# Layer-0 vector instructions cut into pieces, receiver terms fetched four nodes at a time, and the update's weights loaded one stage earlier

### What is the reference?

```python
# layer 0, per edge (x0, x1: rows of a node table taken at src)
tpw = (silu(silu(silu(edge_rbf @ M1) @ M2) @ M3) @ M4).reshape(-1, 4, C)
m0e = tpw[:, 0]*x0*sh0[:, None] + tpw[:, 3]*einsum('ecx,ex->ec', x1, sh1)*inv3
m1e = tpw[:, 1][:, :, None]*x0[:, :, None]*sh1[:, None, :] + tpw[:, 2][:, :, None]*x1*sh0[:, None, None]
msg0 = segment_sum(m0e, rcv); msg1 = segment_sum(m1e, rcv)
# then per node: A0, A1 = msg @ W_lin; polynomials with Wc0, Wc1; @ WB; + h @ Wsc; norm over nodes

def gat_layer(h, src, dst, W, al, ar, b):      # called twice, W1 and W2
    feat = (h @ W).reshape(n, H, F)            # H = 4 heads
    el, er = sum(feat*al, -1), sum(feat*ar, -1)
    e = leaky_relu(el[src] + er[dst], 0.2)
    a = softmax of e over the edges of one dst
    out = segment_sum(feat[src]*a[:, :, None], dst) + b
    return elu(out)
```

### Which lines change?

It has three parts. In layer 0's edge stage the product `dots` is made by four instructions of two edge tiles each instead of one of eight, and the addition in `total` by two (two tiles and one) instead of one of three. For the second GAT layer the receiver terms of four consecutive nodes (16 numbers) are scattered by one index, to the position of the first edge of the four; the terms go to DRAM and come back with four nodes per partition before the scatter; and in the edge stage a segment of the receiver terms is loaded per gathered segment, spread by 16 short scans, masked by the node's number within its four and summed. The new table is zero-filled in layer 0's edge stage. The update's 22 weight loads stand in the stitch.

```diff
@@ layer0_edges: sync
+                        if k == 3:
+                            eng.dma_start(blank[i, :, :], q.zeros[:, :]).then_inc(s_zq, 16)
@@ layer0_edges: vector
                 def total(i, k):
                     eng.wait_ge(s_use.sem, s_use.at(i, k))
-                    m = msg[:, k % 4, 0:BOTH, :, :]
-                    eng.tensor_tensor(m, m, tmp[:, k % 4, 0:BOTH, :, :], ALU.add).then_inc(s_msg.sem, 1)
+                    for t in range(0, BOTH, PIECE):
+                        two = slice(t, min(t + PIECE, BOTH))
+                        m = msg[:, k % 4, two, :, :]
+                        ins = eng.tensor_tensor(m, m, tmp[:, k % 4, two, :, :], ALU.add)
+                    ins.then_inc(s_msg.sem, 1)
...
-                            k1 = own(eng.tensor_tensor(dots[:, :, :, :], gb[:, g, :, 1:4, :], bc(sh[:, g, :, 1:4], 3, [P, 8, 3, C]), ALU.mult))
+                            for t in range(0, 8, PIECE):
+                                two = slice(t, t + PIECE)
+                                ins = eng.tensor_tensor(dots[:, two, :, :], gb[:, g, two, 1:4, :], bc(sh[:, g, two, 1:4], 3, [P, PIECE, 3, C]), ALU.mult)
+                            k1 = own(ins)
@@ stitch: sync (and the same lines leave layer0_update)
+                eng.wait_ge(s_wz, 1)
+                for h in range(2):
+                    for n in range(2):
+                        eng.dma_start(wl[half(h), n, :], a[f"L0_gnn_W_lin{n}"]).then_inc(s_w, 16)
...
+                eng.wait_ge(s_w, 16 * 22)
@@ gat_output(n=1): sync
+                    def again(g):
+                        eng.wait_ge(s_er[g % 2], 16 * times(g, 2))
+                        m = held_by(g)
+                        eng.dma_start(erq[0:m, g, :], by_quad(g)).then_inc(s_erq[g % 2], 16)
@@ gat_output(n=1): gpsimd
                 def scatter(g):
-                    eng.wait_ge(s_f, g + 1)
-                    for i, t in enumerate(tiles_of(g)):
-                        eng.indirect_dma_start(out=q.er_start, out_offset=col(q.first_idx, t), in_=f[g % F][:, i, FR:GR],
-                                               in_offset=None, bounds_check=EP - 1, oob_is_err=False).then_inc(s_sc[g % F], 16)
+                    m = held_by(g)
+                    eng.wait_ge(s_erq[g % 2], 16 * times(g, 2))
+                    eng.indirect_dma_start(out=q.er_quads, out_offset=bass.IndirectOffsetOnAxis(ap=quad_first[0:m, g:g + 1], axis=0), in_=erq[0:m, g, :],
+                                           in_offset=None, bounds_check=EP - 1, oob_is_err=False).then_inc(s_sc, 16)
@@ gat_edges(n=2): vector, at the head of each segment
+                    if quads_ and t0 == 0:
+                        eng.wait_ge(s_start[p].sem, placed)
+                        eng.nop(nofuse=True)
+                        for j in range(QN):
+                            for h in range(H):
+                                k_s = own(eng.tensor_tensor_scan(spread[:, j, h, :], alike[:, bass.ds(first, SBT)], starts[:, p, :, j * H + h], last[:, j, h:h + 1], ALU.mult, ALU.add))
+                        after(k_s)
+                        k_s = own(eng.tensor_copy(last[:, :, :].unsqueeze(3), spread[:, :, :, SBT - 1:SBT]))
+                        after(k_s)
+                        k_s = own(eng.tensor_tensor(spread[:, :, :, :], spread[:, :, :, :], bc(which[:, :, bass.ds(first, SBT)], 2, [P, QN, H, SBT]), ALU.mult))
+                        after(k_s)
+                        k_s = own(eng.tensor_reduce(now[:, :, :], spread[:, :, :, :].rearrange("p j h t -> p h t j"), X, ALU.add))
+                        after(k_s)
```

More of the change, by code:

```diff
@@ L33 @@
 SPARE = 4
+QN = 4
 BIG = 1.0e30
@@ L124, in program @@
         q.samep = sb(top, "samep", [P, CH])
-        q.chunk_node, q.chunk_at, q.chunk_head, q.chunk_fix = (sb(top, "chunk_" + n, [P, 1], I32) for n in ("node", "at", "head", "fix"))
+        q.chunk_node, q.chunk_at, q.chunk_head, q.chunk_fix, q.chunk_quad = (sb(top, "chunk_" + n, [P, 1], I32) for n in ("node", "at", "head", "fix", "quad"))
         q.chunk_link = sb(top, "chunk_link", [P, H])
@@ L134, in program @@
         q.stat = sb(top, "stat", [P, 4])
+        kept = top.enter_context(ExitStack())
+        q.wl = sb(kept, "wl", [P, 2, C])
+        q.wbd, q.wsd = (sb(kept, n, [P, 2, P]) for n in ("wbd", "wsd"))
+        q.wc, q.gmm = sb(kept, "wc", [P, 9]), sb(kept, "gmm", [P, 3])
         with ExitStack() as c:
@@ L154, in program @@
             layer0_norm_and_gat_nodes(nc, q)
+        kept.close()
         for n in (1, 2):
@@ L491, in node_edges @@
         cum, cut, cnt, beg, non = (sb(c, n, [P, P]) for n in ("cum_e", "cut_e", "cnt_e", "beg_e", "non_e"))
+        qc = sb(c, "qc", [P, P // QN])
+        qi = sb(c, "qi", [P, P // QN], I32)
         tr = pb(c, "tr", [P, 3, 512])[:, :, 0:P]
         line = lambda o: q.behind_d[o:o + P * P].rearrange("(t e) -> t e", e=P)
-        s_cut, s_cutT, s_cum, s_out, s_in, s_made, s_T = (q.sem("ne_" + n) for n in ("cut", "cutT", "cum", "out", "in", "made", "T"))
+        s_cut, s_cutT, s_cum, s_out, s_in, s_made, s_T, s_qi, s_qd = (q.sem("ne_" + n) for n in ("cut", "cutT", "cum", "out", "in", "made", "T", "qi", "qd"))
         dv = Count(q.sem("ne_dv"))
@@ L505, in _ @@
                 n = dv.up(eng.tensor_tensor(cnt[:, :], cum[:, :], beg[:, :], ALU.subtract))
+                k_q = dv.up(eng.tensor_tensor(qc[:, :], cum[:, QN - 1::QN], beg[:, 0::QN], ALU.subtract))
+                eng.wait_ge(dv.sem, k_q)
+                k_q = dv.up(eng.tensor_scalar(qc[:, :], qc[:, :], 0.0, SKIP, ALU.is_equal, ALU.mult))
+                eng.wait_ge(dv.sem, k_q)
+                eng.tensor_tensor(qi[:, :], qc[:, :], beg[:, 0::QN], ALU.add).then_inc(s_qi, 1)
                 eng.wait_ge(dv.sem, n)
@@ L537, in _ @@
                 eng.dma_start(beg[:, :], line(0)).then_inc(s_in, 16)
+                eng.wait_ge(s_qi, 1)
+                eng.dma_start(q.quad_d, qi[:, :]).then_inc(s_qd, 16)
+                eng.wait_ge(s_qd, 16)
 def layer0_edges(nc, q):
@@ L547, in layer0_edges @@
     K = 2 * B
+    PIECE = 2
     BOTH = 3
@@ L568, in layer0_edges @@
         po = pb(c, "po", [P, 4, D])
-        s_wz, s_w, s_m4, s_bh = (q.sem("l0_" + n) for n in ("wz", "w", "m4", "bh"))
+        s_wz, s_w, s_m4, s_bh, s_zq = (q.sem("l0_" + n) for n in ("wz", "w", "m4", "bh", "zq"))
+        blank = q.er_quads.rearrange("(p s r) c -> s p (r c)", p=P, r=SBT)
         s_at = [Signal(q.sem(f"at{m}"), inc=16, ahead=1) for m in range(2)]
@@ L866, in stitch @@
         s_tl, s_hd, s_fix, s_in, s_tev, s_out, s_fin = (q.sem("s0_" + n) for n in ("tl", "hd", "fix", "in", "tev", "out", "fin"))
+        s_wz, s_w = q.sem("up_wz"), q.sem("up_w")
+        wl, wbd, wsd, wc, gmm = q.wl, q.wbd, q.wsd, q.wc, q.gmm
+        half = lambda k: slice(k * C, (k + 1) * C)
+        a = q.a
         dv = Count(q.sem("s0_dv"))
@@ L878, in _ @@
                 eng.dma_start(tl[:, :, :], q.sums0.rearrange("(g p e) c -> p g e c", p=TP, e=P)[:, :, P - 1, :]).then_inc(s_tl, 16)
+                eng.wait_ge(s_wz, 1)
+                for h in range(2):
+                    for n in range(2):
+                        eng.dma_start(wl[half(h), n, :], a[f"L0_gnn_W_lin{n}"]).then_inc(s_w, 16)
+                        eng.dma_start(wbd[half(h), n, half(h)], a[f"L0_gnn_WB{n}"]).then_inc(s_w, 16)
+                        eng.dma_start(wsd[half(h), n, half(h)], a[f"L0_gnn_Wsc{n}"]).then_inc(s_w, 16)
+                    eng.dma_start(wc[half(h), 0:5], a["L0_gnn_Wc0"]).then_inc(s_w, 16)
+                    eng.dma_start(wc[half(h), 5:9], a["L0_gnn_Wc1"]).then_inc(s_w, 16)
+                    for k, n in enumerate(("gamma0", "beta0", "gamma1")):
+                        eng.dma_start(gmm[half(h), k:k + 1], a["L0_gnn_" + n].unsqueeze(1)).then_inc(s_w, 16)
+                eng.wait_ge(s_w, 16 * 22)
             @block.vector
@@ L882, in _ @@
                 eng.memset(cb[:, :, 0:1], 0.0)
+                eng.memset(wbd[:, :, :], 0.0)
+                eng.memset(wsd[:, :, :], 0.0).then_inc(s_wz, 1)
                 def carried(x, j):
@@ L1092, in layer0_update @@
     with ExitStack() as c:
-        wl = sb(c, "wl", [P, 2, C])
-        wbd, wsd = (sb(c, n, [P, 2, P]) for n in ("wbd", "wsd"))
-        wc, gmm = sb(c, "wc", [P, 9]), sb(c, "gmm", [P, 3])
+        wl, wbd, wsd, wc, gmm = q.wl, q.wbd, q.wsd, q.wc, q.gmm
         bst, ss = sb(c, "bst", [P, 2 * NQUAD, 6]), sb(c, "ss", [P, 2 * NQUAD])
@@ L1108, in layer0_update @@
         pO = pb(c, "pO", [P, 4, 2 * P])
-        s_wz, s_w, s_sw, s_stat = (q.sem("up_" + n) for n in ("wz", "w", "sw", "stat"))
+        s_sw, s_stat = (q.sem("up_" + n) for n in ("sw", "stat"))
         s_row, s_hs = ([q.sem(f"up_{n}{b}") for b in range(RB)] for n in ("row", "hs"))
@@ L1510, in gat_output @@
             rd = sb(c, "rd", [P, 2, 4, H])
+            erq = sb(c, "erq", [P, NQUAD, QN * H])
+            quad_first = sb(c, "quad_first", [P, NQUAD], I32)
+            held_by = lambda g: size(g) * P // QN
```

(76 more changed lines are left out.)

44 lines of the change are left out of this document (22 added, 22 removed).

### Where does the old version spend its time?

The page is one execution under the profiler, slowest core; times in us unless marked ns, Lnnn a source line. Parts: engine busy times, 40 slices in busy tenths (PEclk is TensorE's granted clock), DMA queues, the critical chain, the costliest instruction groups (busy, mean ns, idle before and its releaser), DMA issues. The chain is left out here.

```text
span 7341.8 us, 62295 instructions
## 1 busy us (share of the span) xinstructions
PE 2433.8 (33%) x11329; PEld 1673.3 (23%) x11329; DVE 5382.4 (73%) x9193; ACT 2187.1 (30%) x5055; POOL 5392.7 (73%) x5323
## 2 busy tenths in 40 slices
PE   4788888888888677000000000005100000000000
PEld 4455555555555466000000000004100000000000
DVE  7788888888888668566666766675566667666678
ACT  3677777777777553000000000002000000000001
POOL 4677777777777654777777777767777777777775
PEclk8899999999999899555555555558655555555555
DMA  7666666666666558666666667664566666676677
GB/s 235 190 189 187 189 186 189 187 189 187 188 189 187 157 142 214 195 221 209 220 211 214 218 209 224 209 200 105 167 207 219 213 213 219 209 222 210 216 225 239
DMA packets 821678, 1467.60 MB, mean 200 GB/s; under 512 B 215769, under 2 KB 552286, under 8 KB 821084
## 3 DMA queue, kind: packets, MB, share of 16 engines
q0 software_dynamic: 250192, 671.13, 33.9%
q1 hardware_dynamic: 571404, 795.57, 31.9%
HBM read 754.20 MB, written 713.36 MB: 200 GB/s over the span
## 5 line engine op out<-in xcount | busy, mean ns | idle before, releaser
L1782 POOL DMA_INDIRECT gb_g<-table,ix_g x3126 | 2964.0, 948 | 954.0 <-issue 949.2
L665 POOL DMA_INDIRECT gb<-table,ix x1563 | 1791.9, 1146 | 493.2 <-issue 475.2
L1888 DVE SCALAR_TENSOR_TENSOR gb_g<-gb_g,same_g,wv 128x256 f32<-128x256 f32 x3024 | 1449.7, 479 | 94.0
L1050 PE MATMUL pm<-ident,tl 128*4 128x128 f32 x2 | 0.7, 373 | 3982.0 <-DMA tl<-sums 3982.0
L1815 ACT ACTIVATE ww<-ee 128x132 f32<-128x132 f32 (+3 forms) x102 | 28.5, 280 | 3613.8 <-DVE ee L1866 3613.8
L698 PE MATMUL po<-parts,sel 128*128 128x256 f32 x3930 | 1015.4, 408 | 237.9 <-DVE parts L808 235.9
L1876 DVE TENSOR_TENSOR wv<-gb_g,ww 128x1024 f32<-128x1024 f32 x782 | 954.6, 1221 | 0.0
L1050 PEld LDWEIGHTS pm<-ident,tl 128*4 128x4 f32 x2 | 0.2, 80 | 3982.8 <-DMA tl<-sums 3982.8
L698 PEld LDWEIGHTS po<-parts,sel 128*128 128x128 f32 x3930 | 755.2, 200 | 477.8 <-DVE parts L808 266.8
L1858 DVE TENSOR_TENSOR ee<-gb_g,held 128x128 f32<-128x128 f32 (+3 forms) x102 | 37.9, 371 | 1059.3 <-DMA gb_g<-table,ix_g 1059.1
L834 DVE TENSOR_TENSOR dots<-gb,sh 128x1536 f32<-128x1536 f32 x196 | 344.5, 1758 | 266.1 <-DMA gb<-table,ix 266.1
(11 more groups left out here) (291 smaller groups left out, 4276.7 us busy)
## 6 DMA issues: line engine op xcount, KB each, us to landing
sums<-gb_g SPq DMA_DIRECT2D x780, 528.0 KB, 3.5
sums<-ost SPq DMA_DIRECT2D x393, 512.0 KB, 3.3
gb_g<-table,ix_g POOLq DMA_INDIRECT x3126, 3.0
gb<-table,ix POOLq DMA_INDIRECT x1563
table<-f SPq DMA_DIRECT2D x48, 520.0 KB, 3.9
x<-in_x SPq DMA_DIRECT2D x50, 256.0 KB, 3.9
at<-in_rbf SPq DMA_DIRECT2D x100, 128.0 KB
hT_d<-hT SPq DMA_DIRECT2D x49, 256.0 KB, 3.2
```

The lines of the kernel that those rows point to most:

```text
L665: eng.indirect_dma_start(out=gb[:, g, j, 0:4, :].rearrange("p a c -> p (a c)"), out_offset=None, in_=q.table0[:, :], in_offset=bass.Indire ...
L1782: eng.indirect_dma_start(out=gb[:, p, j, 0:FR], out_offset=None, in_=q.table1[:, :], in_offset=bass.IndirectOffsetOnAxis(ap=ix[:, p, j:j + ...
L1888: ins = eng.scalar_tensor_tensor(rows[:, t0 + t, 0:D], row, same[:, t:t + 1], wv[k % 2][:, j, :], ALU.mult, ALU.add)
```

### How long did it take before?

| what | value |
|---|---|
| median of three runs | 7352.3 us (7351.48 to 7359.21) |
| profiled execution | 7343.46 us, span 7341.8 us |
| VectorE (DVE) busy | 5382.4 us, 73% of the span |
| GpSimd (POOL) busy | 5392.7 us, 73% |
| TensorE (PE) busy | 2433.8 us, 33% |
| ScalarE (ACT) busy | 2187.1 us, 30% |
| DMA engines, mean share in layer 0's edge stage | 0.6 to 0.7 |
| TensorE in that stage, busy tenths / granted clock tenths | 8 / 8 to 9 |
| TensorE and ScalarE in that stage: L698 + L688 + L681; L745 + L758 + L764 + L740 | 1840.2 us; 1631.3 us |
| VectorE waits at L834 (`dots`) for the gathers of `gb` | 266.1 us over 184 waits |
| VectorE waits at L1858 (`ee`) for the gathers of `gb_g` | 1059.1 us over 96 waits |
| VectorE, four-tile instructions of `gat_output` (L1587, L1594, L1600, L1624), mean of one | 1225, 1228, 1216, 1249 ns |
| 98 row gathers of each `gat_output` (L1551), 196 in all | 973 ns each, 53.3 us of issue time between them |
| 98 row gathers of `layer0_update` (L1157) | waited 22.2 us for PE `pG` |
| VectorE scan of 128x132 (L1862), of 128x68 | 474 ns, 307 ns |
| the 22 weight loads at the head of `layer0_update` (L1124 to L1130) | issued from 2569.67 us, about 0.6 us apart |

### Did it help?

Faster: a run takes 3.8% less time than it did.

The kernel after takes 7073.45 us (median of 8 runs, 7064.97 to 7078.85) against 7351.49 us before on the same chip: a ratio of 0.9619, 95% interval 0.9609 to 0.963, 278 us less. The profiled execution's span is 7080.7 us against 7341.8, 261 us less.

What follows compares the result with a forecast made beforehand. The prediction took GpSimd's issue of indirect DMAs as the bound and summed -150 (layer 0's edges) - 75 (`gat_output`) - 10 (weights) + 10 (contention, indices, round trip) = -225 us, giving 7127 us, 8 in 10 between 7060 and 7205 us.

Steps and rivals of the forecast that it cites:

- layer 0's edges: Layer 0's edge stage: a group goes from 11.6 us to an expected 10.8 us, a gain of about 150 us.
- the first `gat_output`: `gat_output(n=1)`: 98 scatters become 25, 100 us off GpSimd; stage gain about 75 us.
- the moved weights: Layer 0's update: loading the weights earlier frees the head of the update, 10 us gained.
- the second GAT edge stage: GAT 2's edges: added work fits VectorE's wait; contention, quad indices and the round trip cost about 10 us.
- shorter pieces shrink the wait: Layer 0's edges: with pieces of at most 512 elements GpSimd's group could fall from 11.6 to 10.0 to 10.5 us.
- VectorE became the limit, as said: Layer 0's edges: VectorE's group is 10.04 us plus five more instructions at about 0.07 us, 10.4 us.
- an allowance for TensorE: Layer 0's edges: with TensorE 9.4 us busy per group, 10.8 us a group is expected after VectorE's 10.4.
- the chain through ScalarE and TensorE: First `gat_output`: beside 6.4 us of GpSimd and 5.2 us of VectorE per four tiles, it may bind at 7 us or more.
- fits into VectorE's wait for gathers: Second GAT stage: 16 scans and three more instructions, 4.5 us a segment, fit into VectorE's 11 us wait per segment.
- the 10 us allowed for contention and round trips: Cost set against the gains: contention, quad indices and the round trip, about 10 us.

### Why was the prediction right, and where its sizes were off?

The prediction was 7127 us with a range of 7060 to 7205; measured were 7073 us. Direction and place were right, the gain was 278 us instead of 225. The stages of the two traces show the terms: layer 0's edges gave 225 us where 150 were said, the first `gat_output` 56 instead of 75, the moved weights 3 instead of 10, and the second GAT edge stage cost 17 where 10 were allowed. The last three misses go against the first and cancel nearly half of it; that the total lies so near is in that part luck.

**The main cause.** In layer 0's edge stage GpSimd issued gathers (indirect DMAs of 128 table rows) back to back and VectorE waited for them. The prediction said that a gather that starts during a long VectorE instruction with all its inputs in SBUF waits for that instruction's end, and that shorter pieces shrink the wait. The counts bear it out. In the kernel before, in the timeline between 400 and 2200 us, all 155 gathers that started inside `dots` were held, by 0.87 us on average, and all 155 that started inside the addition, by 0.77 us; none of the 619 that started inside the products with one operand from PSUM were. That is 1.64 us in a group of 11.6 us. With the two instructions cut into pieces and nothing else changed the kernel took 233 us less; with `dots` uncut but its second operand read from PSUM (which computes other numbers) 283 us less. The edge stage went from 2295.7 to 2070.4 us. The Trainium skill states this in "SBUF — State Buffer", section "Who interferes with whom": a VectorE instruction with two SBUF inputs contends with a GpSimd instruction that reads SBUF, through a shared read interface; the counts for `dots` and the addition agree with it.

One thing neither the prediction nor these counts tell: it matters when in the instruction the gather starts. Another addition, `gb<-dots` (L840), also reads two SBUF tensors, and 154 gathers started inside it, each within 0.02 us of its start. None was held; instead the addition took 0.73 us, against 0.68 in the kernel after, where no gather starts there. It is no exception by kind: with pieces half as long, 34 gathers started 0.2 us into this same addition, and all were held, by 0.35 us. Of the kernel before:

```profile
1405.24 0.73 DVE L840 TENSOR_TENSOR gb<-dots 128x512 f32<-128x512 f32 x1
...
1407.36 0.94 DVE L847 TENSOR_TENSOR parts<-pt,sh 128x768 f32<-128x768 f32 x1
1407.76 0.95 POOL L665 DMA_INDIRECT gb<-table,ix  x1 [0.30 <-issue]
...
1408.93 0.96 DVE L808 TENSOR_TENSOR parts<-parts 128x768 f32<-128x768 f32 x1
1409.01 1.70 POOL L665 DMA_INDIRECT gb<-table,ix  x1 [0.30 <-issue]
```

The gather that meets L840 starts at 1405.25 and takes 0.95 us. The one inside L847, which reads `pt` from PSUM, is not held either; the one that starts 0.08 us into the addition of L808 is, by 0.75 us.

**VectorE became the limit, as said.** The prediction took 10.04 us of VectorE work for a group of 8 x 128 edges and five more instructions at 0.07 us, 10.4 us; measured are 10.39 us between two starts of `dots`, and 1.9 us of waiting there in the whole stage instead of 266.1. Its rows after:

```profile
L865 DVE TENSOR_TENSOR dots<-gb,sh 128x384 f32<-128x384 f32 x784 | 383.0, 549 | 1.9 <-DMA gb<-table,ix 1.9
...
L836 DVE TENSOR_TENSOR parts<-parts 128x512 f32<-128x512 f32 x393 | 269.9, 687 | 6.8
...
L836 DVE TENSOR_TENSOR parts<-parts 128x256 f32<-128x256 f32 x393 | 163.4, 416 | 0.0
```

**The mis-sized term in layer 0: an allowance for TensorE.** With TensorE's 9.4 us of work a group in view the prediction went from 10.4 up to 10.8 us a group and to a gain of 150 us, without saying what TensorE would hold up. TensorE did not bind: its work in the stage was 1807 us of 2070, less than the 1878 before, at a mean granted clock of 0.99 of full speed (2.4 GHz) against 0.96. Without the allowance the sum would have been (11.6 - 10.4) x 196 = 235 us; measured are 225.3.

**The scatters.** The 98 scatters of receiver terms in the first `gat_output` became 25 and GpSimd's work in that stage fell by 77 us. The stage gained 56.2 us, where 75 were said (the stage took 261.9 to 268.4 us in the five traces without this part, 199.9 to 211.1 in the three with it). GpSimd now waited 42.0 us for the terms to come back from DRAM, and the scatters came every 7.5 us (16 intervals from 4758.54 to 4878.82 us), where the prediction had said that the chain through ScalarE and TensorE may bind at 7 us or more; which wait sets the 7.5 us was not tested. At the end the gathers are over and the scatters stand alone with waits of 5 to 7 us, on the load of the terms:

```profile
4907.14 0.98 POOL L1606 DMA_INDIRECT er_quads<-erq,quad_first  x1 [6.78 <-DMA erq<-er_d]
4913.69 0.98 POOL L1606 DMA_INDIRECT er_quads<-erq,quad_first  x1 [5.57 <-DMA erq<-er_d]
4919.36 0.98 POOL L1606 DMA_INDIRECT er_quads<-erq,quad_first  x1 [4.69 <-DMA erq<-er_d]
```

**The moved weights.** TensorE's first transpose in the update came 9.4 us after the stage's first gather instead of 16.0, but the stage gained 3.2 us and not 10 (to the next stage's first load it is 191.7 to 192.6 us in the five traces without the move, 185.5 to 188.5 in the three with it). GpSimd's wait for TensorE shrank only from 22.2 to 17.4 us, and the gathers (98 of them, 1.25 us and more apart) go on filling most of the stage: the last starts 145.2 us into it, before 149.6.

**The second GAT stage.** That the new work of a segment (16 short scans and three more instructions) fits into VectorE's wait for gathers was right for the loop: that wait fell from 10.8 us a segment (529.9 / 49) to 6.4 (315.9 / 49), and the added work is 219 / 49 = 4.5 us a segment, as estimated. Missed was the end, where VectorE hardly waited in the kernel before (0.43 us for the last pieces). There two of these blocks stand on the path. The scans as a group, and the two blocks:

```profile
L1942 DVE TENSOR_TENSOR_SCAN spread<-alike,last,starts 128x32 f32<-128x32 f32 x720 | 135.8, 273 | 1.5
...
6850.78 3.02 DVE L1942 TENSOR_TENSOR_SCAN spread<-alike,last,starts 128x32 f32<-128x32 bf16 x16
...
6855.59 0.26 DVE L1953 TENSOR_TENSOR ee<-gb_g,scratch 128x64 f32<-128x64 f32 x1
...
6886.32 3.02 DVE L1942 TENSOR_TENSOR_SCAN spread<-alike,last,starts 128x32 f32<-128x32 bf16 x16
...
6891.13 0.25 DVE L1953 TENSOR_TENSOR ee<-gb_g,scratch 128x60 f32<-128x60 f32 x1
```

From the last gather's start to the next stage it is 29.0 us instead of 20.8, 8.2 us more. Another 8.5 us is longer gathers: the time by which they are held there rose from 6.2 to 14.8 us, most of the rise in gathers that start inside scans. These 16.7 us are what the 10 us allowed for contention and round trips should have covered; it is small beside what layer 0 gave. The 5.8 us more before layer 0's first gather show nothing: in traces of kernels that leave that stretch as it was it took 230.7 to 240.2 us.

### What carries over to other kernels?

Where GpSimd's indirect DMAs set the pace, list the VectorE instructions that read two SBUF tensors and look in the timeline at the gathers that start inside them: held time repeats at the same place each period and can be read off. Remove the longest such instruction's hold first, by an operand in PSUM where there is one (`dots` from PSUM took 283 us less with no more instructions, though here its operand does not lie there and the kernel computed other numbers) or by cutting it, and stop when VectorE no longer waits: cutting the addition as well cost 29 us against cutting `dots` alone, and pieces of 192 and 256 elements cost 165 us against pieces of twice that. What a hold costs depends on the others: cutting the addition alone saved 94 us, cutting it on top of `dots` cost 29.

### What was not expected of the hardware?

- Cutting finer made it worse by more than the extra instructions. With eight pieces of 192 and three of 256 elements, 64 of 1278 gathers took 3.0 us, held through many instruction ends, while with pieces of 384, 512 and 256 elements none took over 1.2 us. All 64 started in the last 0.04 us before the next piece; 27 other gathers that started as late in a piece were not held, and what decides between the two was not found.
- Two engines that run with no wait between them fit their periods to each other through these holds. In the kernel after, with only `dots` cut, and with `dots` from PSUM, nearly every gather followed the one before after 0.30 us, never waiting for a buffer, and the held time in a group (0.39, 0.26 and about 0.1 us) was just what the period of a group (10.39, 10.25 and 10.09 us) exceeds 8 x 1.25 us by.
- The Trainium skill's "SBUF — State Buffer", section "A bandwidth-pool intuition that's wrong (but worth ruling out)", gives for a DMA issued by GpSimd beside a VectorE `tensor_copy` a wait until VectorE's instruction ends. The product `dots` in the kernel before agrees (a gather at 1403.12 was held 0.88 us, until 0.12 us before the recorded end of `dots` at 1404.12); the 3.0 us gathers with short pieces do not, and there the measurement decides.
